# Inverse row sums of a masked attention block turned to rows by 32-column matrix products instead of transposes of a spread copy

### What does this kernel compute?

```python
q = (nx @ Wq + bq).reshape(B, S, HEADS, HEAD_DIM)      # B 32, S 256, HEADS 8, HEAD_DIM 32
...
scores = jnp.where(adj_mask[:, None, :, :], scores, NEG)
attn = jax.nn.softmax(scores, axis=-1)                 # divides each query row by its sum
out = jnp.einsum('bhqk,bkhd->bqhd', attn, v).reshape(B, S, H)
out = out @ Wo + bo
x = x + out
...
mlp = jax.nn.gelu(nx @ W1 + b1, approximate=False) @ W2 + b2
return x + mlp
```

### What was edited?

`turn_inverse` no longer transposes `inv_wide`. For each half and each of the four heads it issues a matrix product whose stationary operand is one column of `row_inv`, read 32 times by a step of zero, and whose moving operand is the identity; its result goes to the 32 partitions of that head. `inv_wide`, the copy that fills it and the semaphore `wide_ready` are gone, and `row_inv` has two buffers.

```diff
-        row_inv = sb("row_inv", [P, 4, QT])
-        inv_wide = sb("inv_wide", [P, QT, 4, HD])
+        row_inv = sb("row_inv", [P, 2, 4, QT])
...
             def turn_inverse(j, quad):
                 unit = f"RT{quad}"
-                wait(pe, wide_ready, QUADS * (j - 1) + quad + 1)
+                wait(pe, inv_ready, QUADS * (j - 1) + quad + 1)
                 wait_free(pe, j, unit)
                 for q in range(QT):
-                    last = pe.transpose(bank_of(unit)[:, P * q:P * q + P],
-                                        inv_wide[:, q].rearrange("p g d -> p (g d)"), ident[:])
+                    for g in range(4):
+                        last = pe.matmul(bank_of(unit)[HD * g:HD * g + HD, P * q:P * q + P],
+                                         row_inv[:, quad % 2, g, q:q + 1].broadcast_to([P, HD]), ident[:],
+                                         start=True, stop=True)
                 last.then_inc(filled[plan.bank(unit)], 1)
...
             def invert(j, quad):
                 a = j - 1
-                wait(dve, wide_ready, QUADS * a + quad)
+                if quad >= 2:
+                    wait_filled(dve, j, f"RT{quad - 2}")
+                elif plan.has(j, 2):
+                    wait_filled(dve, j, f"RT{quad + 2}", back=1)
                 wait(dve, probs_ready, 2 * (STEPS * a + 4 * quad + 4))
-                nc.vector.reciprocal(row_inv[:], row_sum[:, 4 * quad:4 * quad + 4, :]).then_inc(inv_ready, 1)
-                if quad > 0:
-                    wait_filled(dve, j, f"RT{quad - 1}")
-                wait(dve, inv_ready, QUADS * a + quad + 1)
-                nc.vector.tensor_copy(inv_wide[:], row_inv[:].rearrange("p g q -> p q g").unsqueeze(3)
-                                      .broadcast_to([P, QT, 4, HD])).then_inc(wide_ready, 1)
+                nc.vector.reciprocal(row_inv[:, quad % 2], row_sum[:, 4 * quad:4 * quad + 4, :]).then_inc(inv_ready, 1)
```

More of the change, by code:

```diff
@@ L231, in gnn_block @@
         pt_filled, pt_by_act, pt_by_dve = sem("pt_filled"), sem("pt_by_act"), sem("pt_by_dve")
-        inv_ready, wide_ready = sem("inv_ready"), sem("wide_ready")
+        inv_ready = sem("inv_ready")
         pv_done, attn_ready, attn_hi_ready, attn_lo_by_pool, attn_lo_by_dve = (
```

### What did one profiled run look like?

How to read it: one execution, slowest core, us unless ns; L and a number is a source line. 1 busy time by engine, 2 the same in 40 slices (tenths; PEclk the granted TensorE clock), 3 DMA queues, 4 the chain that set the end, 5 groups by cost and what they waited for, 6 DMA issues and landing times.

```text
span 929.1 us, 22034 instructions
## 1 busy us (share of the span) xinstructions
PE 863.2 (93%) x6460; PEld 750.8 (81%) x6460; DVE 733.1 (79%) x2105; ACT 594.6 (64%) x1602; POOL 333.1 (36%) x309
## 2 busy tenths in 40 slices
PE   4679999999999999999999999999999999999978
PEld 4558888888888878888887888888888888888857
DVE  3577978888797888879788887888888797887854
ACT  1385767668576765857677585767748576675832
POOL 1422617144161613426152342615225161432312
PEclk9899999999999999999999999999999999999979
DMA  6636345271734518163361816337081542707100
GB/s 198 150 84 145 78 118 127 58 171 40 174 80 104 139 45 181 40 161 93 92 151 35 191 40 148 94 89 165 21 197 47 135 108 76 175 16 175 54 12 23
DMA packets 77873, 98.24 MB, mean 106 GB/s; under 512 B 17936, under 2 KB 44816, under 8 KB 77840
## 3 DMA queue, kind: packets, MB, share of 16 engines
q1 hardware_dynamic: 77840, 97.83, 42.8%
HBM read 22.29 MB, written 8.39 MB: 33 GB/s over the span
## 4 chain that ended last, share of the span: by engine, by line
PE 85%; DVE 8%; issue 3%; SPq 2%; DMA 1%; ACT 1%; DVEq 0%; POOL 0%; POOLq 0%; ACTq 0%
PE dense L504 19%; PE dense L360 19%; PE dense L435 17%; PE pt_bank L392 10%; PE pv_bank L408 7%; PE score_bank L376 7%; DVE inv_wide L764 4%; SPq L286 2%; DVE probs L743 2%; PE dense L419 2%; PE dense L447 2%; PE dense L457 1%; DVE probs_t L753 1%; DMA probs<-in_wq 1%; PE pv_bank L347 0%
## 5 line engine op out<-in xcount | busy, mean ns | idle before, releaser
L586 ACT ACTIVATE probs<-probs,neg_max 128x256 f32<-128x256 f32 x512 | 254.2, 500 | 5.3 <-DVE neg_max L743 5.1
L743 DVE CUSTOM_DVE_ANT_0 probs<-score_bank,mask_add 128x256 f32<-128x256 f32 x512 | 192.7, 418 | 49.1 <-PE pt_bank L392 43.8
L435 PE MATMUL dense<-w_hi,hid_hi 128*128 128x256 f32 x512 | 162.5, 317 | 0.0
L392 PE MATMUL pt_bank<-ident,probs 128*128 128x128 f32 x1024 | 155.2, 274 | 1.1 <-DVE probs_t L753 1.1
L435 PE MATMUL dense<-w_hi,hid_lo 128*128 128x256 f32 x512 | 144.5, 282 | 0.0
L435 PE MATMUL dense<-w_lo,hid_hi 128*128 128x256 f32 x512 | 144.4, 282 | 0.0
L647 ACT ACTIVATE hidden<-dense,b_col 128x512 f32<-128x512 f32 x128 | 88.3, 690 | 86.3 <-PE dense L504 55.7
L990 POOL TENSOR_TENSOR hid_lo<-hidden,hid_hi 128x512 fp32r<-128x512 f32 x64 | 82.5, 1289 | 166.0 <-DVE hid_hi L827 166.0
L376 PE MATMUL score_bank<-stack 128*128 128x256 f32 x512 | 107.3, 297 | 22.8 <-DVE neg_max L743 14.3
L392 PEld LDWEIGHTS pt_bank<-ident,probs 128*128 128x128 f32 x1024 | 118.0, 141 | 10.5 <-issue 5.3
L376 PEld LDWEIGHTS score_bank<-stack 128*128 128x128 f32 x512 | 80.9, 191 | 44.5 <-DVE neg_max L743 21.6
(11 more groups left out here) (98 smaller groups left out, 1920.5 us busy)
## 6 DMA issues: line engine op xcount, KB each, us to landing
stack<-proj SPq DMA_DIRECT2D x512, 128.0 KB, 2.4
norm<-in_x SPq DMA_DIRECT2D x16, 512.0 KB, 3.7
x_mid<-in_x SPq DMA_DIRECT2D x16, 512.0 KB, 3.7
out<-result SPq DMA_DIRECT2D x32, 256.0 KB, 2.2
probs_t<-in_w SPq DMA_DIRECT2D x2, 1024.0 KB, 9.7
adj_u<-in_adj SPq DMA_DIRECT2D x16, 128.0 KB, 3.5
probs<-in_wq SPq DMA_DIRECT2D x1, 256.0 KB, 6.0
probs<-in_wk SPq DMA_DIRECT2D x1, 256.0 KB, 6.2
```

The costliest lines, as they stand in the source:

```text
L392: last = pe.transpose(pt_bank[t % 2][:, S * k + P * q:S * k + P * q + P], probs[:, t % 4, q, P * k:P * k + P], ident[:])
L435: last = pe.matmul(bank_of(unit)[:, H * u:H * u + H], hid[a][:, piece, P * tile:P * tile + P], split["w2"][b][:, piece, :], start=(piece = ...
L586: nc.scalar.activation(probs[:, t % 4, q, :], probs[:, t % 4, q, :], ACT.Exp, bias=neg_max[:, t, q:q + 1], scale=-1.0, accum_out=row_sum[: ...
L743: nc.vector.tensor_tensor_reduce(probs[:, t % 4, q, :], score_bank[t % 2][:, S * q:S * q + S], mask_add[:, QT * b + q, :], -SCALE, HUGE, A ...
```

### What were the times without the change?

| what | value |
|---|---|
| time, median of 3 runs | 929.67 us |
| span of the profiled execution | 929.1 us |
| mean granted TensorE clock | 0.989 |
| TensorE matmul (PE) busy | 863.2 us, 93% |
| VectorE (DVE) busy | 733.1 us, 79% |
| ScalarE (ACT) busy | 594.6 us, 64% |
| GpSimd (POOL) busy | 333.1 us, 36% |
| chain that ended last: PE, DVE | 85%, 8% |

### What happened to the run time?

The kernel now needs 0.97% less time.

The changed kernel takes 920.67 us, the median of 4 runs (920.25 to 920.90); the kernel before took 929.22 us beside it. The ratio is 0.9903, with a 95% interval of 0.9889 to 0.9917: it is faster by about 8.6 us.

The account below looks back on a forecast made before the run. The prediction took TensorE to bound the kernel where the change acts, with VectorE holding it only in each group's first quad. It summed 929.7 - 21 (the wait) + 17 (the added products) to about 926 us, range 916 to 939 us.

Parts of the forecast that it names:

- The wait is worth 19 to 22 us and goes away in full: First quad of each of 16 groups: TensorE's wait for the copy to inv_wide ends, 19 to 22 us gained.
- It is GpSimd's addition that makes the copy slow: First quad of each group: the 2.19 us copy to inv_wide was only said to have a GpSimd addition beside it.
- VectorE's other savings are off the path: Other three quads of each group: the copy is done in time, so the rest of VectorE's saving gains nothing.
- 16 instructions of 32 columns cost 0.5 to 0.62 us for a quad: TensorE, all 64 quads: 0.28 to 0.40 us more each, 18 to 26 us; 0.27 us taken, 17 us in all.
- The estimate by columns: TensorE, each quad: the new products take half of line 408's 1.00 us, so 0.5 us.
- the price might move: TensorE, each quad: the change to 32-column tiles is paid ahead of the new products, no longer ahead of line 408.
- the 0.62 us of the weight loads: TensorE, each quad: the new products go at the pace of line 408's weight loads, 0.62 us.
- The strongest way to the other side: New products, each quad: 1.00 us, 0.78 us more, 50 us in all, 958 us; slower by over 0.2% had chance 0.29.

### Why the time fell by 8.6 us, and where the prediction stood

The main cause: before, TensorE stood idle in the first of four quads of each group, for a VectorE copy that spreads the inverse row sums. That copy took 2.2 us because a 2.36 us addition of GpSimd was running beside it. The change has no such copy, so the wait ends. Moving GpSimd's addition away in the kernel before, with nothing else changed, brought the copy to 0.29 us and the kernel from 929.2 to 908.0 us. On the changed kernel the same move did nothing (920.6 us against 920.7 us). So the gain of the change is this wait, all of it but 3 us at most, and the products that replace the transposes are a loss of about 13 us.

**The wait is worth 19 to 22 us and goes away in full.** Right. The timeline has it at 1.4 us in one group, which is 22.4 us in 16; the moved addition gave 21.2 us; the products in the first quad alone gave 17.2 us, which is 20.6 us before their own price of 16 x 0.21 us.

**It is GpSimd's addition that makes the copy slow.** The prediction only said that it ran beside it; the moved addition shows it as the cause, as the copy's length follows what GpSimd runs beside it: 2.2 us beside the addition of 2.36 us, 0.58 us beside an operation of 0.74 us, 0.29 us beside none. In the first two cases it ends about 0.15 us after GpSimd's operation. The Trainium skill, page "SBUF — State Buffer", section "Who interferes with whom", says that a VectorE copy in its two-port mode and GpSimd take one pair of ports as an exclusive lock and that the second to come blocks fully. The traces here agree: the copy started 0.33 us after the addition and ended 0.15 us after it. That this copy ran in the two-port mode is inferred from how it behaved; no run shows the mode.

**VectorE's other savings are off the path.** Right within 3 us. With the products in the other three quads alone, 48 of 64 copies were gone and the kernel took 939.4 us, 10.2 us longer. In the changed kernel VectorE has 53 us less to do, and 27 us of that shows up as more waiting for TensorE in two rows, its mask operation and its PSUM copy (busy us, mean ns | idle us before), where the idle time was 49.1 and 3.7 us:

```profile
L744 DVE CUSTOM_DVE_ANT_0 probs<-score_bank,mask_add 128x256 f32<-128x256 f32 x512 | 192.9, 418 | 67.9 <-PE pt_bank L391 57.3
...
L754 DVE COPY probs_t<-pt_bank 128x512 f32<-128x512 f32 x128 | 87.8, 686 | 12.0 <-PE pt_bank L391 12.0
```

What may have been on the path is small: TensorE's wait for the masked scores fell from 14.3 to 11.3 us. TensorE may also come to that wait later by its added products, and no run tells the two apart.

**16 instructions of 32 columns cost 0.5 to 0.62 us for a quad where two transposes cost 0.22 us; I take 0.27 us more, 17 us.** That every product is two instructions was right (16 for a quad, 1024 in all). The size of this term is the step that was off: in the chain of waits it is 0.21 us a quad (0.57 + 0.86 us for the inversion and its product with V, where it was 0.22 + 1.00 us), 13.4 us in all. The times agree: 10.2 us more with the products in 48 of the 64 quads alone, and 12.6 us between the kernels with and without the change once GpSimd's addition is moved in both. Two readings made it too large. The estimate by columns halved the full 1.00 us of the products with V, but 0.14 us of that was the price of going over from 128-column to 32-column tiles. The bare products with V take 0.86 us and half of that is 0.43 us, as issuing the new products twice shows (0.44 us for the second set). And the price was already paid in the kernel before, one group of instructions later, so that what is added is 0.43 - 0.22 = 0.21 us. The forecast's 0.50 - 0.22 = 0.28 us held half of the price once more, 0.07 us; it named that the price might move, and took off only 0.01 us for it. The second reading, the 0.62 us of the weight loads, was no floor: the new loads, as many and as wide, take 0.38 us for the 16.

**The strongest way to the other side: products bound by the instruction, so that 16 of them take 1.00 us and the kernel 958 us.** It did not happen: an instruction with half the columns took half the time, 0.027 us in the second set of products against 0.054 us in the products with V. The Trainium skill, page "TensorE: Matmul & The Clock Gate", section "Part 3: Packing small matmuls — row/col tiling", says that matmuls addressed to different 32x32 tiles of the array run concurrently. The trace agrees: a product with V, 32 columns wide and with 256 columns of data, adds 0.054 us, where a full-width MLP product with as much data adds 0.12 us (three hold 0.35 us of the chain).

The sum with the measured terms, the wait as the moved addition gave it, is 929.2 - 21.2 + 13.4 = 921.4 us, against 920.7 us measured and 926 us forecast. The time lay in the range of 916 to 939 us. Of the 5 us missed, nearly 4 are the price of the products and 0.5 is that the kernel before took 929.2 us beside the change and not 929.7; the last 1 us is within the uncertainty of the times, of about 1.3 us.

### What carries over to other kernels?

When an engine waits for a short operation that takes several times its usual length in one place, look at which other engine is running there before changing what the operation does: here moving one GpSimd instruction was worth 21 us, and the change that got rid of the copy 8.6 us. The changed kernel still has a place of this kind: once in a group VectorE's subtraction that writes `hid_lo` takes 2.76 us, where most take 0.69 us, beside another GpSimd addition of 2.57 us, and right behind it TensorE waits 0.74 us for VectorE's masked scores. What moving that addition would give, no run shows. A change that takes a wait away and adds a price in every round is worth applying only where the wait is: the same products in one quad of four gave 17.2 us. And when work of a small-tile shape is put ahead of more such work, read the price of the change of shape out of the neighbour's row first, since it moves rather than adds.

### What did the runs show of the hardware?

- A reciprocal of VectorE costs by its elements far more than a copy: 8 elements on each partition take 0.198 us and 256, each input read 32 times, take 1.746 us, 6.2 ns for each one added between these two sizes, where other 256-element operations of this kernel take 0.42 us.
- That reciprocal, whose length stayed within 15 ns in 64 places, isn't held up by GpSimd, while a float32 copy from SBUF to SBUF of the same 256 elements takes 0.29 us alone and 2.2 us beside a long GpSimd addition.
- Going from 128-column to 32-column tiles on TensorE costs about 0.14 us, once for each run of such products: 16 products with V hold 1.00 us behind transposes and 0.86 us behind other 32-column products. The way back shows too, in both kernels: two score products hold 0.43 us right behind the products with V and 0.24 us elsewhere. What in TensorE takes this time isn't shown.
- Stationary operands that read one column 32 times by a step of zero load as others do: 109 ns for one, as for the 32 different columns of V.
